# Products into an unread bank while TensorE waits for the layer norm

### Which function is being tuned?

```python
x = x + jnp.tanh(g_xattn[0]) * _L0_xattn_ref(_layernorm(x, axis=-1), ctx_4096, ...)
x = x + jnp.tanh(g_ffn[0]) * _L0_ffn_ref(_layernorm(x, axis=-1), ...)
...
x = x + jnp.tanh(g_xattn[3]) * _L3_xattn_ref(_layernorm(x, axis=-1), ctx_4096, mask_1x1xSxS2_ff0, ...)
x = x + jnp.tanh(g_ffn[3]) * _L3_ffn_ref(_layernorm(x, axis=-1), ...)
```

### What does the change do?

```diff
+        def keep_busy(pe, bank, count):
+
+            for _ in range(count):
+                pe.matmul(bank, cT_hi[:, 0, 0:P], cT_hi[:, 0, 0:CTX], start=True, stop=True)
+
+        BUSY = {1: (0, 0, 0, 6, 5), 2: (12, 4, 4, 0, 5), 3: (0, 0, 0, 6, 5), 4: (2, 4, 4, 0, 5),
+                5: (0, 0, 0, 6, 5), 6: (8, 5, 4, 0, 5), 7: (0, 0, 0, 6, 0)}
+
         def ln_tensor(pe, k):
             if k == 0:
                 pe.wait_ge(const_dma, 16)
+            if k == 2:
+                pe.wait_ge(f0_xn, NT)
             for t in range(NT):
+                if k:
+                    keep_busy(pe, psO[:, :] if k % 2 else ln_banks[NT - 1], BUSY[k][t])
                 pe.wait_ge(ln_xn, NT * k + t + 1)
                 for c in range(DC):
                     mm = pe.transpose(ln_banks[t][:, c * P:(c + 1) * P], xn_f[:, t % 2, c * P:(c + 1) * P],
                                       ident[:, :])
                 mm.then_inc(ln_tp, 1)
+            if k:
+                keep_busy(pe, psO[:, :], BUSY[k][NT])
```

### What does the profiler show before the change?

How to read it: one execution, slowest core, us unless ns; L and a number is a source line. 1 busy time by engine, 2 the same in 40 slices (tenths; PEclk the granted TensorE clock), 3 DMA queues, 4 the chain that set the end, 5 groups by cost and what they waited for, 6 DMA issues and landing times.

```text
span 2026.6 us, 33785 instructions
## 1 busy us (share of the span) xinstructions
PE 1910.8 (94%) x11138; PEld 1635.6 (81%) x11138; DVE 1392.4 (69%) x2507; ACT 1061.5 (52%) x2413; POOL 928.2 (46%) x998
## 2 busy tenths in 40 slices
PE   6999999999779999998999999998799999999998
PEld 5888888888658888886767888887588889888986
DVE  5777777767778888887235656656576667667665
ACT  4776767767444545542125455542265555556552
POOL 3654655645556566653323232232254444445432
PEclk9999999999979999999989999998799999999999
DMA  4222222221311121121210010001110111011101
GB/s 149 85 58 81 84 73 88 65 68 58 105 42 63 53 67 52 58 72 30 73 57 14 27 34 6 32 2 48 57 53 12 47 48 47 17 47 48 37 1 49
DMA packets 47774, 106.79 MB, mean 53 GB/s; under 512 B 6128, under 2 KB 19952, under 8 KB 44192
## 3 DMA queue, kind: packets, MB, share of 16 engines
q1 hardware_dynamic: 47648, 105.14, 16.3%
HBM read 98.37 MB, written 6.75 MB: 52 GB/s over the span
## 4 chain that ended last, share of the span: by engine, by line
PE 84%; DVE 9%; issue 3%; ACT 2%; POOL 1%; DMA 0%; DVEq 0%; ACTq 0%; POOLq 0%
PE psX L429 28%; PE psQ L429 15%; PE psO L429 14%; PE psS L429 12%; PE psT L913 7%; PE psSX L429 3%; PE psT L429 2%; PE psX L1010 1%; DVE p_sb L1116 1%; DVE nbias L1120 1%; DVE pT_lo L1132 1%; DVE xn_f L567 1%; DVE qscr L1092 1%; DVE ln_stat L557 1%; PE psS L610 1%
## 5 line engine op out<-in xcount | busy, mean ns | idle before, releaser
L1557 POOL TENSOR_SCALAR p_sb<-p_sb,rrec 128x512 f32<-128x512 f32 (+1 forms) x288 | 233.8, 812 | 493.9 <-DVE rrec L1128 493.9
L1386 ACT ACTIVATE pT_hi<-psT 128x512 fp32r<-128x512 f32 (+2 forms) x384 | 234.9, 612 | 306.7 <-PE psT L913 306.1
L1132 DVE TENSOR_TENSOR pT_lo<-psT,pT_hi 128x512 fp32r<-128x512 f32 (+2 forms) x384 | 271.2, 706 | 63.2 <-ACT pT_hi L1386 62.5
L429 PE MATMUL psO<-pT_hi,v_hi 128*128 128x256 f32 (+1 forms) x832 | 253.4, 305 | 18.0 <-DVE pT_lo L1132 16.3
L429 PE MATMUL psO<-pT_lo,v_hi 128*128 128x256 f32 (+1 forms) x832 | 235.1, 283 | 0.0
L429 PE MATMUL psO<-pT_hi,v_lo 128*128 128x256 f32 (+1 forms) x832 | 235.0, 282 | 0.0
L913 PE MATMUL psT<-ident,p_sb 128*128 128x128 f32 x1408 | 212.9, 274 | 10.7 <-POOL p_sb L1557 7.2
L913 PEld LDWEIGHTS psT<-ident,p_sb 128*128 128x128 f32 x1408 | 172.4, 141 | 49.6 <-POOL p_sb L1557 9.8
L429 PE MATMUL psQ<-xnT_hi,wq_hi 128*128 128x512 f32 x428 | 180.3, 421 | 9.9 <-DVE xnT_lo L589 4.2
L429 PEld LDWEIGHTS psO<-pT_hi,v_hi 128*128 128x128 f32 (+1 forms) x832 | 153.3, 184 | 25.2 <-DVE pT_lo L1132 20.9
L429 PE MATMUL psQ<-xnT_hi,wq_lo 128*128 128x512 f32 x428 | 172.6, 403 | 0.0
(11 more groups left out here) (484 smaller groups left out, 5102.1 us busy)
## 6 DMA issues: line engine op xcount, KB each, us to landing
wq_f<-in_a_wq SPq DMA_DIRECT2D x108, 256.0 KB, 2.7
wo_f<-in_a_wo SPq DMA_DIRECT2D x24, 1024.0 KB, 4.9
wkv_f<-in_a_wkv SPq DMA_DIRECT2D x16, 512.0 KB, 3.7
mask_sb<-in_codes SPq DMA_DIRECT2D x32, 174.0 KB, 2.4
qscr<-in_amax SPq DMA_DIRECT2D x32, 174.0 KB, 2.3
w<-qscr SPq DMA_DIRECT2D x32, 174.0 KB, 1.9
wo_f<-in_f_wT SPq DMA_DIRECT2D x3, 1024.0 KB, 4.9
wo_f<-in_a_wo SPq DMA_DIRECT2D x4, 768.0 KB, 4.4
```

The lines of the kernel that those rows point to most:

```text
L429: mm = pe.matmul(dst, w, m, start=(first and k == 0), stop=(last and k == n - 1))
L1132: L.t_lo.inc(dve.tensor_tensor(pT_view(L, pT_lo, j), t_view(L, j), pT_view(L, pT_hi, j).bitcast(F32), ALU.subtract))
L1386: L.t_hi.inc(act.activation(pT_view(L, pT_hi, j), t_view(L, j), ACT.Copy))
L1557: L.s_norm.inc(pool.tensor_scalar(p_view(L, j), p_view(L, j), rrec[:, j:j + 1], 1.0, ALU.mult, ALU.mult))
```

### How fast was the old version?

| | before |
|---|---|
| median of three runs | 2027.99 us (2025.11 to 2036.49) |
| the profiled execution: its time / its span | 2028.37 / 2026.6 us |
| mean granted clock of TensorE | 0.975 |
| PE matmul busy | 1910.8 us, 94% of the span |
| DVE busy | 1392.4 us, 69% |
| ACT busy | 1061.5 us, 52% |
| POOL busy | 928.2 us, 46% |
| chain that ended last, PE's part | 84% |
| chain that ended last, DVE's part | 9% |

### Faster or slower?

New time over old: 0.997, so close to no change.

| | before | after |
|---|---|---|
| median | 2026.56 us (20 runs, 2023.49 to 2036.49) | 2020.63 us (20 runs, 2016.20 to 2025.98) |
| ratio | | 0.997, 95% interval 0.996 to 0.9979 |
| the profiled execution: time / span | 2028.37 / 2026.6 us | 2020.36 / 2018.6 us |
| mean granted clock of TensorE | 0.975 | 0.986 |

What follows compares the result with a forecast made beforehand. PE was taken to bound the kernel, 94% of the span. Gains of 1.7 + 1.7 + 8 + 4.5 = 16 us, less seven overruns of 0.3, gave 14, shrunk to 13: 2015 us, range 2007 to 2025.

Steps and rivals of the forecast that it cites:

- the sum of the clock: At the borders, added products keep PE's clock up in the work behind: 16 us won.
- 1.7 each at norms 1 and 3: First and third border: half of the low-clock stretch of about 3.4 or 3.5 us is won, 1.7 us each.
- 8 at norms 2, 4 and 6: Before a next attention: 2 us each in the final projection, 0.6 us for last transposes, about 8 us together.
- 4.5 at norm 5: Fifth border: the router's small products take 10 us at half clock, 3 us more follow; up to 6.5, counted 4.5.
- six before tile 3 overrun by about 0.3 us: Gap before tile 3's transposes: six added products overrun by about 0.3 us, charged at seven borders.
- the likeliest case: At the borders: 16 us won, less only seven overruns of 0.3 us, gives 14 us.
- The rival: At six borders the clock falls despite the products, each takes 0.4 us, adding 14 us: 2042 us; chance 0.05.
- the 13 us forecast: Whole kernel: 14 us net, shrunk by one for delays that DVE's chain takes back, 2028 to 2015 us.
- faster by over 0.5%: Whole kernel: outcome given chance 0.62, against 0.33 for within 0.5% and 0.05 for slower.

### Why the prediction had the direction and the sum of the clock right, and the cost wrong

**The main cause.** The change is faster because PE streams columns while it waits for the norm, so that its clock stays at 1.00 into the work behind. With the same 101 products made 8 columns wide in place of 512 the kernel took 1.0051 of the time before (2038.05 us; mean clock 0.972, the median of its runs), with 512 columns 0.997 (2020.07 us, 0.986): 0.8%, 16 us, by width alone. Against the kernel before, only 6 us (2026.56 to 2020.63 us) are left, since the products also stand in the way of useful work, and since thin ones were no neutral baseline: they made the kernel 11 us slower.

**The clock.** The prediction put 16 us on the clock (1.7 each at norms 1 and 3, 8 at norms 2, 4 and 6, 4.5 at norm 5). Pairing each PE instruction of the profile before with the same one after gives 15.4 us. That step was right in sum, and partly by luck, as its errors cancelled. Norm 5 gave 6.3 us: the products of the router, which opens the mixture of experts there, ran at full clock in full (20 in 2 us against 12), in 5.2 us in place of 10.1. Norm 3 gave 0.6: PE was 1.5 us further ahead there, until a wait of 0.67 us for VectorE (946.58 us) took half of it back. At norm 4 the clock fell ahead of the norm (1031.7 us), behind a wait of 1.39 us inside the feed-forward that the change leaves as it is, and the gain was 1.3.

**The cost.** The step that failed is the overrun of the added products, "six before tile 3 overrun by about 0.3 us", taken for all seven borders, 2 us in all, though only norms 1, 3, 5 and 7 have six there. The paired instructions show 7.1 us: 1.3, 0.8, 0.9, 3.3 and 0.8 at norms 1, 3, 4, 5 and 7. There were two errors.
- Before the change PE had only 0.4 us idle ahead of tile 3 at norms 3, 5 and 7. Six products of 0.23 us take 1.4 us at full clock, and took 2.3 us at norm 5, where most ran at half. They delayed PE by 0.8, 1.6 and 0.8 us. At norm 1 it had 1.3 us idle there, and the six cost nothing.
- The five behind the last tile were counted as free in the likeliest case. But the ternary feed-forward (norm 1) and the router (norm 5) start with tile 0 alone, and the next attention at norm 4 has a projection of the context that needs no tile at all: there PE had work, and the five delayed it by 1.2 us (norms 1 and 4) and 1.7 us (norm 5). Only at norm 3, where the feed-forward waits for all four tiles, and at norms 2 and 6 are they hidden.

**The rival.** The prediction's way to a slower kernel, 2042 us, was that the clock falls in spite of the products, so that each takes 0.4 us. That did occur, at norm 5, for one stretch of about 3.4 us: the products there delayed PE by 3.3 us, and by 2.0 us in a kernel with products at the odd norms alone, in whose profile the clock stayed up. But it came at one border and not at six. The five behind the last tile are not what makes the clock fall: with them made thin it fell at norm 5 all the same, and it stayed up both in the profile without them and in that of the odd norms alone, which has them.

**The total.** 2020.6 us lies within the range of 2007 to 2025, but the gain of 5.9 us is a little under half of the 13 us forecast: in the first pair of profiles the borders bring 8.4 us in place of 14, and the two profiles differ by 8.0 us where the medians differ by 5.9. The gain of 0.3% also means that "within 0.5%" came true, not "faster by over 0.5%", which had 0.62.

**What was not foreseen at all.** Leaving out the ten products behind the last tile at norms 1 and 5 should have saved 3 us and made the kernel 2029.15 us instead. Putting them back only 8 columns wide gave 2018.65 us. The difference, 10.5 us by the medians and 9 by the ratios, appears in layer 3's attention, as two pauses of PE at the returns of the loop, 9.4 us in all against 3.0, with half clock behind each. The number of PE's instructions was all that the edit changed there. That the loop's code then lies otherwise, and more of it has to be fetched before PE can go on, is the reading that fits: inside each long pause the profile's instruction queue moves a block of 16 KB, and PE goes on 1.3 to 1.4 us after it has landed; the short pauses of the other kernels have none inside. Where the code lies is not shown. The Trainium skill, "Runtime: NRT & Kernel Launch", section "Instruction fetch mechanics", says that a taken branch to code outside what is held makes the engine wait for a fetch. The block inside the long pauses agrees with that.

**What stays open.** Products at the even norms alone and at the odd ones alone gave 0.9998 and 0.9999 of the time before, both together 0.997. In the paired profiles the borders of either kernel did gain (6.0 us at the even norms, 4.6 us at norm 5), but each lost about as much where nothing was added: 2.8 us at a half-clock stretch at 520 us, ahead of all the added products, and more at others; the odd norms' kernel also lost 2.1 us at a return of layer 3's loop. Why these losses outweigh the gains in the medians of 11 runs isn't shown. These kernels differ in PE's instruction count too, and single profiles, which differ by several us in stretches like the one at 520 us, can't divide 6 us among causes. Nor is it settled why the kernel with all products thin is 11 us above the one before. Its profile is 10 us behind: 3.0 us are delays at norms 1, 4 and 5, and most of the rest goes with more time at half clock (2 x 0.030 x 2036.7 = 122 us against 101). Its mean clock is 0.970 to 0.973 in all five runs, against 0.973 to 0.978 before, so it isn't one execution; what lowers it stays open.

### What carries over to other kernels?

Work that only holds the clock pays where PE would be idle and has dense work behind; ahead of each block of it, ask which input the next useful instruction needs, and put none where that input is there already. Price the filler at half clock too, as that is when it hurts. To measure what such a part is worth, keep the number of instructions and change their width: leaving them out changes the number of instructions, and ten fewer cost about 9 us here, more than the part itself.

### What did the runs show of the hardware?

- The router's 128x136 products did not lift the clock: they ran back to back for 10 us at 0.50, with PE busy 2.00 of 2.00 us (12 in 2 us), in the kernel before, in the one with products at the even norms alone, and in the two with thin products at all four odd norms. Where they started at 1.00, it stayed at 1.00 (20 or 21 in 2 us). In all nine profiles these products kept the level that they started at: 10.1 us in four, 5.2 or 5.3 us in five. That is why norm 5 was the largest gain.
- The same kernel has different stretches in different executions. The one at 520 us is in one of the two profiles of the change, with PE's instructions the same up to it. The Trainium skill, "TensorE: Matmul & The Clock Gate", section "What's actually happening", says that the window by which the clock is set is free-running and does not start anew with the kernel; the two profiles agree with that. Such stretches limit how much one profile can prove here: mean clocks of before's runs go from 0.973 to 0.979.
- Ten matmuls fewer ahead of layer 3's loop, five of them about 1060 us and five about 210 us ahead, took the longest pause at the loop's returns from 1.8 to 5.0 us, with a 16 KB block of the instruction queue inside each of the two long pauses.
- A 128x512 product of the fast 32-bit type starts 0.23 us behind the one ahead at full clock and 0.43 us at half (medians of the query projections in the profile before: 0.228 and 0.427 us).
